# First attention of a fused block: another order of work on TensorE and ScalarE

**Profile.** One profiled execution on the slowest core, in us unless ns is written; L12 is line 12 of the kernel. 1 busy time (PEld: TensorE's weight loads), 2 busy tenths in 40 slices (PEclk: granted clock), 3 DMA queues, 4 the chain that ended last, 5 costly groups with the idle time before them and its releaser, 6 DMA issues. The chain is left out here.

```text
span 963.7 us, 14428 instructions; the slowest of 8 cores (956.7 to 963.7 us)
## 1 busy us (share of the span) xinstructions
PE 724.0 (75%) x5216; PEld 469.1 (49%) x5216; DVE 772.3 (80%) x1226; ACT 582.6 (60%) x865; POOL 353.3 (37%) x252
## 2 busy tenths in 40 slices
PE   3877868888888888744657666629926896899995
PEld 1555656666666666522222232225424583465553
DVE  3468898888888888949999999955668765888885
ACT  2366776777777777544778989845732543344431
POOL 1034345566656666639999000020005011000000
PEclk8698999999999999986989999968958797999999
DMA  7700000000000000023222000000041000011101
GB/s 224 231 4 6 7 4 6 31 29 6 7 9 7 7 6 4 1 80 128 78 73 80 12 0 1 1 22 1 1 135 50 1 2 1 17 51 52 63 1 45
DMA packets 36785, 35.76 MB, mean 37 GB/s; under 512 B 12258, under 2 KB 33124, under 8 KB 36708
## 3 DMA queue, kind: packets, MB, share of 16 engines
q1 hardware_dynamic: 35972, 34.25, 11.4%
q0 software_dynamic: 192, 0.52, 0.2%
q10 hardware_dynamic: 544, 0.00, 0.0%
HBM read 24.28 MB, written 10.49 MB: 36 GB/s over the span
## 5 line engine op out<-in xcount | busy, mean ns | idle before, releaser
L323 POOL TENSOR_TENSOR first_probs<-first_row_min,first_probs 128x1024 f32<-128x1024 f32 x64 | 120.4, 1902 | 190.4 <-DVE first_row_min L610 190.4
L939 PE MATMUL psum<-w_gu,ffn_in_h 128*128 128x512 f16 x384 | 99.7, 400 | 61.9 <-ACT ffn_in_h L1025 45.0
L600 DVE SCALAR_TENSOR_TENSOR first_probs<-psum,first_mask 128x1024 f32<-128x1024 f32 x64 | 77.9, 1217 | 47.8 <-PE psum L368 47.8
L1035 ACT ACTIVATE ffn_x<-psum 128x1536 f16<-128x1536 f32 x64 | 93.9, 1468 | 27.8 <-DVE ffn_in_fold L1167 25.1
L382 PE MATMUL psum<-ident,first_probs 128*128 128x128 f32 x512 | 71.3, 284 | 45.3 <-ACT first_probs_t L501 39.8
L505 ACT ACTIVATE first_probs<-first_probs 128x1024 f32<-128x1024 f32 x64 | 67.7, 1059 | 57.4 <-POOL first_probs L323 57.4
L1652 PE MATMUL psum<-res 128*128 128x512 f16 x408 | 97.7, 391 | 0.0
L603 DVE SCALAR_TENSOR_TENSOR first_probs<-first_probs 128x1024 f32<-128x1024 f32 x64 | 90.9, 1421 | 2.2
L939 PEld LDWEIGHTS psum<-w_gu,ffn_in_h 128*128 128x128 f16 x384 | 34.1, 101 | 119.2 <-ACT ffn_in_h L1025 52.7
L382 PEld LDWEIGHTS psum<-ident,first_probs 128*128 128x128 f32 x512 | 58.7, 145 | 59.6 <-issue 52.7
L368 PE MATMUL psum<-wide,first_q_rows 64*128 64x256 f32 x512 | 74.9, 412 | 12.5 <-DVE first_probs L600 12.5
(11 more groups left out here) (296 smaller groups left out, 1490.4 us busy)
## 6 DMA issues: line engine op xcount, KB each, us to landing
res<-x SPq DMA_DIRECT2D x16, 512.0 KB, 9.1
h_spill<-res SPq DMA_DIRECT2D x32, 256.0 KB, 2.2
res<-expert_cols SPq DMA_DIRECT2D x17, 384.0 KB, 3.3
first_mask<-mask SPq DMA_DIRECT2D x32, 64.0 KB, 1.9
wide<-ctx_T SPq DMA_DIRECT2D x2, 512.0 KB, 7.3
x_spill<-res SPq DMA_DIRECT2D x2, 512.0 KB, 2.8
wide<-x_spill SPq DMA_DIRECT2D x2, 512.0 KB, 6.2
out<-wide SPq DMA_DIRECT2D x8, 128.0 KB, 1.9
```

The source lines that it names most:

```text
L323: nc.gpsimd.tensor_tensor(v, bc(row_min[:, u % 2, t], 2, KEYS), v, ALU.subtract).then_inc(s["shifted"], 1)
L600: nc.vector.scalar_tensor_tensor(v, ps_s[:, :, :], -SCALE / ABSENT, bc(mask[:, u % MASKS, t], 1, HEADS), ALU.mult, ALU.mult).then_inc(s["m ...
L939: last = nc.tensor.matmul(g.psum[:, 3 * j + b, :], h16[:, n % 2, k, j, :], w_gu[:, 0, k, S * b:S * (b + 1)], start=(k == 0), stop=(k == KC ...
L1035: nc.scalar.activation(x[:, n % 2, j, GATE:UP + 1, :].rearrange("p m n -> p (m n)"), banks, ACT.Abs, scale=1.0 / WS)
```

**Starting point.**

| | before |
|---|---|
| time, median of 3 runs | 966.34 us (965.12 to 978.38) |
| profiled execution, its own time | 965.51 us |
| its span, slowest core (core 3) | 963.7 us |
| spans of all cores | 956.7 to 963.7 us |
| busy over the span | PE 724.0 (75%), DVE 772.3 (80%), ACT 582.6 (60%), POOL 353.3 (37%) |
| L600, one per tile | 64 times, starts from 38.9 to 402.4 us |

**Computes.**

```
B, S, D, H = 16, 512, 256, 16          # 64 keys per batch, head width K = D // H = 16
q = split_heads(layernorm(x) @ Wq + bq)
k = split_heads(ctx @ Wk + bk);  v = split_heads(ctx @ Wv + bv)
score = einsum('bhqd,bhkd->bhqk', q, k) / sqrt(K) * mask
score = where(score == 0, -1e9, score)
align = softmax(score, axis=-1)
x = x + merge_heads(einsum('bhqk,bhkd->bhqd', align, v)) @ Wo + bo
```

**Modification.** TensorE, in iteration n: the score product of half 0 of the next unit is issued at the end of the iteration, ahead of `weigh`, where it stood at the start of the next iteration, behind `weigh`. The score product of half 1 stands ahead of `turn(.., 0)`. The query product stands between `turn(.., 0)` and `turn(.., 1)`. ScalarE: the two copies of turn 0 come first, ahead of the logarithm and exponential of the sums; the copies to q_rows come next, then the copies of turn 1, then the first part of the split heads; the normalisation stands ahead of the two exponentials (in iteration 4 it stands behind the one-time key and value work). No instruction is added or taken away.

```diff
--- before.py
+++ after.py
@@ -400,16 +400,6 @@
                 pe.wait_ge(w_loaded[0], 16)
                 keys(0)
                 for n in range(N + OUT):
-                    if live(n, SC):
-                        u = n - SC
-                        pe.wait_ge(s["q_kept"], u + 1)
-                        if u == 0:
-                            pe.wait_ge(s["kbd_early"], KC)
-                        if u == EARLY * TPB // PAIR:
-                            pe.wait_ge(s["kbd"], KC)
-                        if u == HALF * TPB // PAIR:
-                            pe.wait_ge(s["kbd"], 3 * KC)
-                        score(u, 0)
                     if live(n, OUT):
                         u = n - OUT
                         pe.wait_ge(s["h_kept"], min(n - HT, N))
@@ -424,12 +414,10 @@
                                     last = nc.tensor.matmul(ps_y[:, t], o_parts[:, u % 2, a, k, P * t:P * (t + 1)], wo[:, b, k],
                                                             start=(k == 0 and i == 0), stop=(k == KC - 1 and i == 2))
                         last.then_inc(s["projected"], 1)
-                    if live(n, PT):
-                        turn(n - PT, 0)
                     if live(n, SC):
                         score(n - SC, 1)
                     if live(n, PT):
-                        turn(n - PT, 1)
+                        turn(n - PT, 0)
                     if live(n, QP):
                         u = n - QP
                         pe.wait_ge(s["h_kept"], u + 1)
@@ -442,6 +430,8 @@
                                 last = nc.tensor.matmul(ps_q[:, m], wq[:, k, P * m:P * (m + 1)], h_rows[:, u % 2, k],
                                                         start=(k == 0), stop=(k == KC - 1))
                         last.then_inc(s["q"], 1)
+                    if live(n, PT):
+                        turn(n - PT, 1)
                     if live(n, HT):
                         u = n - HT
                         pe.wait_ge(s["normed"], u + 1)
@@ -453,6 +443,16 @@
                             for k in range(KC):
                                 last = nc.tensor.transpose(ps_h[:, k, P * t:P * (t + 1)], normed[:, u % 2, t, P * k:P * (k + 1)], g.ident32[:, :])
                         last.then_inc(s["h_t"], 1)
+                    if live(n + 1, SC):
+                        u = n + 1 - SC
+                        pe.wait_ge(s["q_kept"], u + 1)
+                        if u == 0:
+                            pe.wait_ge(s["kbd_early"], KC)
+                        if u == EARLY * TPB // PAIR:
+                            pe.wait_ge(s["kbd"], KC)
+                        if u == HALF * TPB // PAIR:
+                            pe.wait_ge(s["kbd"], 3 * KC)
+                        score(u, 0)
                     if n == 2:
                         pe.wait_ge(w_loaded[1], 16)
                         pe.wait_ge(loaded["value_bias"], 16)
@@ -500,6 +500,16 @@
                         act.wait_ge(s["p_t"], 2 * tile + half + 1)
                         nc.scalar.copy(probs_t[:, t, pairs], ps_p[:, pairs]).then_inc(s["p_t_out"], 1)
 
+                def normalise(u):
+                    act.wait_ge(s["stats"], 1 + (u >= STATS[1].start // PAIR) + (u >= STATS[2].start // PAIR))
+                    if u >= 2:
+                        act.wait_ge(s["h_t"], u - 1)
+                    for t in range(PAIR):
+                        tile = PAIR * u + t
+                        last = nc.scalar.activation(normed[:, u % 2, t], g.res[:, tile, :], ACT.Identity, bias=g.shift[:, tile:tile + 1],
+                                                    scale=g.rstd[:, tile:tile + 1])
+                    last.then_inc(s["normed"], 1)
+
                 def exponent(u, t):
                     act.wait_ge(s["shifted"], PAIR * u + t + 1)
                     nc.scalar.activation(probs[:, u % 2, t], probs[:, u % 2, t], ACT.Exp, scale=-ABSENT).then_inc(s["exp"], 1)
@@ -510,6 +520,8 @@
                 act.wait_ge(loaded["columns"], 32)
                 keys(0)
                 for n in range(N + OUT):
+                    if live(n, PT):
+                        copy_out(n - PT, 0)
                     if live(n, OT):
                         u = n - OT
                         act.wait_ge(s["av"], u + 1)
@@ -518,15 +530,6 @@
                         nc.scalar.activation(inverse[:, :, :], ps_d[:, :, :], ACT.Ln).then_inc(s["log"], 1)
                         act.wait_ge(s["log"], u + 1)
                         nc.scalar.activation(inverse[:, :, :], inverse[:, :, :], ACT.Exp, scale=-1.0).then_inc(s["recip"], 1)
-                    if live(n, PT):
-                        copy_out(n - PT, 0)
-                        copy_out(n - PT, 1)
-                    if live(n, OT):
-                        u = n - OT
-                        act.wait_ge(s["heads"], u + 1)
-                        if u >= 2:
-                            act.wait_ge(s["projected"], u - 1)
-                        nc.scalar.copy(o_parts[:, u % 2, 0], heads_out[:, u % 2]).then_inc(s["o_hi"], 1)
                     if live(n, QP):
                         u = n - QP
                         act.wait_ge(s["q"], u + 1)
@@ -535,25 +538,25 @@
                         for m in range(KC):
                             last = nc.scalar.activation(q_rows[:, u % 2, m], ps_q[:, m], ACT.Identity, bias=g.query_bias[:, m:m + 1])
                         last.then_inc(s["q_kept"], 1)
+                    if live(n, PT):
+                        copy_out(n - PT, 1)
+                    if live(n, OT):
+                        u = n - OT
+                        act.wait_ge(s["heads"], u + 1)
+                        if u >= 2:
+                            act.wait_ge(s["projected"], u - 1)
+                        nc.scalar.copy(o_parts[:, u % 2, 0], heads_out[:, u % 2]).then_inc(s["o_hi"], 1)
                     if live(n, HT):
                         u = n - HT
                         act.wait_ge(s["h_t"], u + 1)
                         if u >= 2:
                             act.wait_ge(s["q"], u - 1)
                         nc.scalar.copy(h_rows[:, u % 2], ps_h[:, :, :]).then_inc(s["h_kept"], 1)
+                    if live(n, 0) and n != SC:
+                        normalise(n)
                     if live(n, SC):
                         exponent(n - SC, 0)
                         exponent(n - SC, 1)
-                    if live(n, 0):
-                        u = n
-                        act.wait_ge(s["stats"], 1 + (u >= STATS[1].start // PAIR) + (u >= STATS[2].start // PAIR))
-                        if u >= 2:
-                            act.wait_ge(s["h_t"], u - 1)
-                        for t in range(PAIR):
-                            tile = PAIR * u + t
-                            last = nc.scalar.activation(normed[:, u % 2, t], g.res[:, tile, :], ACT.Identity, bias=g.shift[:, tile:tile + 1],
-                                                        scale=g.rstd[:, tile:tile + 1])
-                        last.then_inc(s["normed"], 1)
                     if n == 2:
                         act.wait_ge(s["cleared"], 9)
                         store_values(0)
@@ -563,6 +566,7 @@
                     if n == SC:
                         keys(1)
                         store_values(1)
+                        normalise(SC)
                     if n == PT:
                         store_values(2)
                         store_values(3)
```

**Estimate beforehand.** The prediction took TensorE and VectorE together to bound the first attention: 10.76 - 1.34 + 0.45 = 9.87 us, plus 0.1, about 10.0 us a unit. Saving 0.78 us a unit gave 966.3 - 23 = 943 us, between 931 and 957.

**After the run.** Faster: a run takes 3.1% less time than it did.

| | before | changed | ratio, 95% interval |
|---|---|---|---|
| time, median | 966.59 us (6 runs) | 939.86 us (937.29 to 941.72, 6 runs) | 0.969 (0.9635 to 0.9745) |
| profiled execution, its own time | 965.51 us | 937.29 us | |
| its span, slowest core | 963.7 us (core 3) | 935.5 us (core 0) | |
| busy over the span | DVE 80%, PE 75% | DVE 84%, PE 76% | |
| maskings, first to last start, that core | 38.9 to 402.4 us | 34.9 to 373.6 us | |

The kernel is 3.1% faster by the ratio and 2.8% by the medians. The kernel before, disturbed runs left aside, took 965 to 968 us in 12 runs and 973 to 980 us in 15 (one or two cores some 10 us longer; why isn't shown), and no other kernel here splits so.

What follows compares the result with a forecast made beforehand.

Steps and rivals of the forecast that it cites:

- The score product comes behind the values product, so moving it frees VectorE: First attention, TensorE's order: half 0's score product moved ahead takes VectorE's 1.34 us idle time per unit off the path.
- What VectorE gets back: First attention, VectorE's second fill: it too falls into GpSimd's work, adding an estimated 0.45 us a unit.
- a tight ring between the engines: First attention's unit: TensorE's 9.53 us lies close under VectorE's limit and ScalarE must meet its turns, adding 0.1 us.
- The count of units: First attention's loop: about 31 units at 0.78 us make 24 us; early units may save 1 or 2 us less.
- The way to the other side: VectorE waits for the reciprocal behind two copies, 1.17 us a unit: adds 36 us, near 1003 us; chance of slower 0.05.
- 24 - 1 us forecast: First attention's loop: 24 us saved over about 31 units, less 1 or 2 us for early units; 23 us taken off.

**Why the forecast of 943 us held, and where its reason did not.**

**The cause of the gain.** In the kernel before two engines each stood idle once a unit of 10.77 us: VectorE for 1.34 us, until TensorE's score product of half 0 was done, and TensorE for 1.25 us in front of turn 1, until ScalarE had copied turn 0. The new order takes both waits away. It is TensorE's part of it that does so: with TensorE's order alone (ScalarE as before) VectorE waited for nothing, 0.33 us were left of TensorE's wait, and the kernel took 941.47 us, with a unit of 9.99 us, beside 939.86 us and 10.00 us for the whole change and 966.59 us before. VectorE, busy 39.72 of 40 us, then sets the pace. ScalarE's order alone gave 964.43 us and a longer unit, 11.00 us.

**"The score product comes behind the values product, so moving it frees VectorE": this step failed.** The prediction took this one place for the cause. With the product moved and nothing else, the kernel took 965.33 us and the unit 10.72 us: VectorE no longer waited for half 0's scores and waited 0.87 to 1.10 us for half 1's, which still stood behind the values product, the projection and turn 0. With everything but this move the kernel took 949.37 us and the unit 10.16 us. What the prediction missed is that TensorE had a wait of its own in its order. TensorE's 9.53 us of work and the 1.25 us in front of turn 1 make 10.78 us, the unit of the kernel before; with the one product moved this wait was still 1.2 us on average, the work didn't fit into 10 us, and another product was late instead. The step is wrong in its share and not altogether: put on top of all the other moves, this one took the kernel from 949.37 to 939.86 us, 9.5 of the 26.7 us.

**Neither of the two moves tried alone does it.** The query product between the turns fills TensorE's wait; alone it gave 955.48 us and a unit of 10.38 us, since the values product then waited for the head product or the copy of turn 1, and held the next score product up. The move of half 0's product alone is worth 0.04 us a unit, on top of the rest it is worth 0.16 us (10.16 to 10.00). Half 1's product ahead of turn 0 wasn't tried by itself, nor were ScalarE's copies of turn 0 moved forward with nothing else, so their shares are open.

**What VectorE gets back: right in kind, small in size.** The prediction added 0.45 us a unit for fills (VectorE's second operation on the scores) that run beside GpSimd's work, from 1.67 + 1.22 us. They became 1.98 + 1.58 us, so 0.67 us. It also added 0.1 us for a tight ring between the engines; that is zero, as VectorE waits for nothing any more. The sum was 10.76 - 1.34 + 0.45 + 0.1, about 10.0; by the measured terms it is 10.76 - 1.34 + 0.67 = 10.09, and 0.09 us less comes of a masking of 1.20 instead of 1.22 us and of VectorE's operations following each other with an overlap of 0.08 us where the gap had been. The errors nearly cancelled, by luck, and the unit was 10.00 us.

**The slow second fill is GpSimd's doing, which a run shows; for the first fill it is inferred.** With GpSimd's bias add cut to 8 of 256 columns (the rest of the bias left out) the second fill went from 1.58 to 1.23 us, the unit from 10.00 to 9.64 us and the kernel to 929.62 us. The fill has both inputs in SBUF. The masking has one input in PSUM and one in SBUF, and took 1200 to 1225 ns in all 64 calls of the changed kernel; the row minimum has one input in SBUF and took 1202 to 1211 ns. Both ran beside GpSimd's shift, a row minimum at 218.10 us and the masking at 219.89 us, while the shifts of the unit went from 218.25 to 222.01 us. The Trainium skill, in "SBUF — State Buffer", "Who interferes with whom", says that a VectorE instruction with two SBUF inputs contends with a GpSimd instruction that reads SBUF, and one with at most one SBUF input doesn't, outside the two-port modes. The durations of the fill, the masking and the row minimum agree with it.

**The count of units.** The prediction took 31 units at 0.78 us and expected less of the early ones. The later ones gave 0.77 us each from 160 to 360 us. The early ones gave more: the eighteenth masking started 117.8 us after the first before and 108.8 us after it now, 9.0 us less in eight and a half units, over 1 us each. There each engine's new order alone gives most of it: 108.4 us with only TensorE's and 110.2 us with only ScalarE's, though ScalarE's makes the later units longer. The query product between the turns alone gave 114.5 us, the product of half 0 alone 117.3 us. The maskings of the two slowest cores took 24.8 us less, against 24 - 1 us forecast, and with an earlier first masking on top the total came out 3 us under the 943 us.

**The way to the other side didn't come about.** The fear was that VectorE would wait for the reciprocal, which ScalarE now computes behind two copies. In the changed kernel VectorE waits for nothing from 200 to 240 us.

**What to carry to other kernels.**

When an engine waits for a product that comes late in TensorE's order, look first whether TensorE itself idles somewhere in the same iteration; an independent product belongs in that gap, and without it an earlier place for one product here only made another one late. Find all waits of the loop and judge the moves together: here two moves gave 0.04 and 0.4 us a unit alone, and TensorE's whole order gave 0.77. When the last wait of VectorE goes, price what its two-input SBUF operations will now run beside on GpSimd; here that took half of the 1.34 us back.

**What the runs showed of the hardware.**

GpSimd's durations in the profile seem to hold waiting too. The same split (L327, one per unit) took 1.16 us when it started 0.6 us before a fill and 2.15 us when it started 0.9 us into the fill of 1.98 us, and the bias add went the other way, from 2.25 to 1.29 us; the sum of the two stayed at 3.4 us. VectorE's fill of 1.22 us took 1.98 us where it started 0.9 us before the end of GpSimd's shift, 1.58 us where it started 0.5 us before the end of the bias add. Both engines' numbers look like an operation that waits for the other and then runs at its own speed, and not like two that share; no run here tells these apart for certain.
